# Expert outputs added to the tokens in DRAM by scatters, in place of a results memory and two combining passes

## The chip, the cores and the metric

The kernel runs on one core of one Trainium2 chip. The metric is the device time of one execution in microseconds (us); the profiler also gives the span of one profiled execution, from its first instruction to its last, and every row below is from that execution. PE is TensorE, DVE VectorE, ACT ScalarE, POOL GpSimd, and SP the engine that issues the plain transfers.

## What is computed

The input is 8192 tokens of 128 float32 values (32 sequences of 256). Three residual steps follow one another, each on the layer-normalized tokens:

```
x = x + 0.5 * ffn(layernorm(x))        # first mixture of experts
x = x + attention(layernorm(x))        # causal linear attention, 16 heads of 8
x = x + 0.5 * ffn(layernorm(x))        # second one, same weights

def ffn(x):                            # x: 8192 x 128
    top_v, top_i = top_k(x @ gate_w, 2)            # 8 experts, 2 per token
    top_p = softmax(top_v)
    expert_out = sum over the 2 experts of top_p * (silu(x @ Wg[e]) * (x @ Wu[e])) @ Wd[e]   # inner 352
    shared = (silu(x @ Sg) * (x @ Su)) @ Sd                                                   # inner 176
    return expert_out + shared
```

## The kernel before

The tokens stay in SBUF in `X` as 16 groups of 512 tokens (`NG` = 16, `NJ` = 4 tiles of 128). The program has five phases, with a barrier (`phase_end`, L250 to 252: every engine drains, adds to `s_phase` and waits for all) between them.

Phase 1, the first FFN stage (0 to about 212 us): for each group DVE chooses two experts per token and a place for each choice (`choose`, `place`), ACT turns the margin of the two logits into the softmax weights (`words`, written to `PR`), POOL scatters the normalized row of each token twice to the DRAM memory `routed` by indirect DMA (`scatter`, L463, 8 of 128 rows for each group), PE and DVE compute the shared expert and add it to `X` (`shared_add`, L1147). In the last group DVE makes the block tables (`tables`): which expert and which rows each of the 72 blocks of 256 routed rows has (`eb`, `row_i`). SP writes rows of padding behind each expert's rows (`pads`).

Phase 2, the expert stage (212 to 475 us): 72 blocks, sorted by expert. SP loads a block's rows (`load_block`, four buffers `xe`); PE turns them and multiplies (`block_gate_up`, then `block_down` two blocks later); ACT applies silu (L649) and makes the high half of the hidden values (L654); DVE multiplies (L1198), makes the low half (L1055), copies the turned rows (L1203) and computes for each row a place in the results memory (L1205). ACT (`results`) copies the places to `eidx` (L662) and evacuates the 256 outputs from PSUM to `ey` (L663); both have two buffers, so that ACT waits there until the transfer of two blocks earlier has landed (`s_results[u]`) and POOL has gone on (`s_carrier`). POOL (`results`) waits for ACT, runs a one-element instruction (L469, `carrier`) and issues two indirect DMAs of 128 rows of 512 bytes (L471) to `expert_results`, which has a row for each token and choice. Rows of padding fall outside of the bounds.

Phase 3, the attention stage with the second FFN's routing (475 to 1037 us): a software pipeline over the groups (`streams`), in which every engine's order is written out by hand. For each group SP loads the two result rows of its tokens into `Y` (`load_results`, L382), ACT multiplies them by `PR` (`weigh`, L631), POOL adds them to `X` (`combine`, L492 and a drain at L493, between `outer(m + 1, 1, 1)` and `row_low`), and DVE takes the moments (`moments(1, m + 3)`, L1077) after a wait for `s_combined`. For the first two groups DVE does all of it (`combine_first`, L1242, with drains L1245). POOL's other work in a step is the outer products of the keys and values (`outer`, L485, four of them), two low halves (`low`, L478) and the 8 scatters of the group before (L463). `deviations` (L1087 to L1098) on DVE starts each step; ACT's `norm_high` (L551, L611) waits for it, and POOL's `low` (L478, `xa`) for ACT.

Phase 4, the expert stage again (1037 to 1298 us). Phase 5, the last stage (1298 to 1341.5 us): SP loads the results (`load_last`, L386), ACT weighs one of two (`weigh_last`, L639), DVE weighs the other and adds both (`combine_last`, L1253 and L1257), and SP stores the group to `out` (`store`, L403).

## Time and profile before

| What | Value |
|---|---|
| time, median of 3 runs | 1346.89 us (1346.51 to 1347.3) |
| time of the profiled execution | 1343.22 us |
| its span | 1341.5 us |
| busy shares of the span: PE, DVE, POOL, ACT | 75%, 71%, 63%, 50% |
| mean granted TensorE clock | 0.904 of full speed |
| indirect DMAs of POOL: of results, of routed rows | 288, 256 |

The span is what the rows describe; the time of the same execution is 1.72 us longer, and the median of the unprofiled runs 3.67 us above that. A busy share is a mean over stages with different limits, so each stage has to be read by itself. "Idle before" in a row is the time that its engine stood still right before it, and what ended it.

### The profile page before, as it was taken

Reading aid. Unit: us, or ns where it says so; the run is one execution under the profiler, and the core shown is the slowest. Engines: PE = TensorE matmul, PEld = TensorE weight load, DVE = VectorE, ACT = ScalarE, POOL = GpSimd, SP = SyncE. Lnnn points to the kernel's source line nnn. Section 1 sums busy time; section 2 is a strip of 40 time slices with the busy share of each in tenths; the row PEclk is TensorE's granted clock in tenths of the full one; section 3 lists DMA queues with packets and bytes.
Section 4 is the critical chain, followed back from the end, with each engine's and each line's share of the span. In section 5 each row is a group of like instructions: output and inputs, shape, how many; then the busy total and the mean of one; then the engine's idle time right before and its main releaser. Section 6 shows DMA issues by size and latency. Waiting matters only on the chain. (4 is left out here: it accounts for less than half of the span.)

```text
span 1341.5 us, 31846 instructions
## 1 busy us (share of the span) xinstructions
PE 1011.2 (75%) x8972; PEld 752.0 (56%) x8973; DVE 945.8 (71%) x2439; ACT 665.4 (50%) x1459; POOL 842.0 (63%) x876
## 2 busy tenths in 40 slices
PE   2656656999999827787788877888853999999940
PEld 1333335888888714444444444454432888888840
DVE  6777674666666536688888888888873566666647
ACT  5456542555555522455555555554431455555535
POOL 3577673777777723367677777777635477777750
PEclk9799897999999958789999999999985999999975
DMA  9311132222222120010011111100003222222229
GB/s 276 78 47 52 47 80 62 74 75 76 76 75 76 39 63 16 16 33 32 32 32 32 47 32 34 37 20 20 17 17 71 68 78 77 72 76 77 70 73 318
DMA packets 103321, 86.79 MB, mean 65 GB/s; under 512 B 13717, under 2 KB 95055, under 8 KB 103278
## 3 DMA queue, kind: packets, MB, share of 16 engines
q1 hardware_dynamic: 85870, 52.41, 15.1%
q0 software_dynamic: 17408, 33.87, 7.7%
q8 instruction: 19, 0.31, 0.1%
q14 instruction: 24, 0.20, 0.1%
HBM read 45.01 MB, written 43.30 MB: 66 GB/s over the span
## 5 line engine op out<-in xcount | busy, mean ns | idle before, releaser
L471 POOL DMA_INDIRECT expert_results<-ey,eidx x288 | 286.7, 995 | 79.4 <-issue 78.8
L463 POOL DMA_INDIRECT routed_rows<-row,idx x256 | 251.6, 983 | 73.6 <-issue 70.2
L1055 DVE SCALAR_TENSOR_TENSOR ehT<-eh,ehT 128x768 f16<-128x768 f32 x144 | 138.0, 958 | 161.7 <-ACT ehT L654 161.7
L771 PE MATMUL PSUM<-eT,WGU 128*128 128x256 f16 x864 | 237.1, 274 | 0.0
L772 PE MATMUL PSUM<-eT,WGU 128*128 128x256 f16 x864 | 237.0, 274 | 0.0
L773 PE MATMUL PSUM<-eT,WGU 128*128 128x256 f16 x864 | 237.0, 274 | 0.0
L649 ACT ACTIVATE esil<-PSUM 128x768 f32<-128x768 f32 x144 | 116.7, 810 | 242.2 <-PE PSUM L773 242.2
L874 PE MATMUL PSUM<-space,upto 128*128 128x320 f32 (+1 forms) x384 | 171.2, 562 | 13.0 <-DVE prod L1269 13.0
L771 PE MATMUL PSUM<-WD,ehT 128*128 x864 | 159.5, 220 | 16.1 <-issue 9.9
L773 PE MATMUL PSUM<-WD,ehT 128*128 x864 | 157.7, 220 | 0.0
L772 PE MATMUL PSUM<-WD,ehT 128*128 x864 | 157.6, 220 | 0.0
L485 POOL TENSOR_TENSOR space<-qk,val 128x1152 f32<-128x1152 f32 x64 | 138.4, 2175 | 18.9 <-DVE qk L1262 18.6
L1198 DVE SCALAR_TENSOR_TENSOR eh<-PSUM,esil 128x768 f32<-128x768 f32 x144 | 136.9, 951 | 7.8 <-ACT esil L649 7.8
L469 POOL TENSOR_TENSOR carrier<-ones 128x1 f32<-128x1 f32 x144 | 71.8, 498 | 92.1 <-ACT ey L663 91.9
L874 PEld LDWEIGHTS PSUM<-space,upto 128*128 128x128 f32 x384 | 80.8, 220 | 76.1 <-issue 65.3
L654 ACT ACTIVATE ehT<-eh 128x768 f16<-128x768 f32 x144 | 120.3, 835 | 3.5 <-DVE eh L1198 3.5
L551 ACT ACTIVATE xn<-X,shift,rstd 128x128 f32 (+1 forms) x128 | 52.5, 482 | 118.7 <-DVE shift L1098 118.7
L1269 DVE TENSOR_TENSOR prod<-PSUM,qk 128x1152 f32<-128x1152 f32 x64 | 86.6, 1353 | 33.7 <-PE PSUM L874 29.2
L771 PEld LDWEIGHTS PSUM<-WD,ehT 128*128 128x128 f16 x864 | 84.6, 98 | 27.5 <-issue 25.8
L478 POOL TENSOR_TENSOR xa<-xn,xa 128x512 f16<-128x512 f32 x16 | 18.5, 1157 | 115.8 <-ACT xa L611 115.8
L1272 DVE TENSOR_REDUCE space<-prod 128x144 f32<-128x1152 f32 x64 | 86.6, 1353 | 6.2 <-issue 0.5
L773 PEld LDWEIGHTS PSUM<-eT,WGU 128*128 x864 | 85.0, 98 | 10.5
(192 smaller groups left out, 2440.1 us busy)
## 6 DMA issues: line engine op xcount, KB each, us to landing
xe<-routed_rows SPq DMA_DIRECT2D x144, 130.0 KB, 2.2
space<-expert_results SPq DMA_DIRECT2D x64, 256.0 KB, 3.4
expert_results<-ey,eidx POOLq DMA_INDIRECT x288
X<-in_L_attn_x_dram SPq DMA_DIRECT2D x16, 256.0 KB, 5.0
routed_rows<-row,idx POOLq DMA_INDIRECT x256, 2.3
out_dram<-X SPq DMA_DIRECT2D x16, 256.0 KB, 4.5
routed_rows<-pad_rows SPq DMA_DIRECT2D x24, 130.0 KB, 6.0
space<-in_L_ffn_Wg_dram SPq DMA_DIRECT2D x1, 1408.0 KB, 8.5
```

The costliest lines, as they stand in the source:

```text
L463: pool.indirect_dma_start(routed, bass.IndirectOffsetOnAxis(ap=idx[u][:, k, j:j + 1], axis=0), row[u][:, j, :], None).then_inc(s_scattered ...
L471: pool.indirect_dma_start(result, bass.IndirectOffsetOnAxis(ap=eidx[u][:, h:h + 1], axis=0), ey[u][:, h, :], None, bounds_check=K * T - 1, ...
L485: pool.tensor_tensor(kv[:, q, a, :].rearrange("p (h j i) -> p h j i", h=HEADS, j=VD), k4, v4, ALU.mult).then_inc(s_outer, 1)
L649: act.activation(esil[u][:, :], PSUM[:, 1536 * u:1536 * u + 768], ACT.Silu, scale=2.0 ** -(SX + SWT)).then_inc(s_block_silu, 1)
L654: act.activation(ehT[u][:, 0, :, :], eh32[u][:, :].rearrange("p (c t) -> p c t", c=NC), ACT.Copy).then_inc(s_block_high, 1)
L771: pe.matmul(dst, a[0], b[0], start=start, stop=False)
L772: pe.matmul(dst, a[0], b[1], start=False, stop=False)
L773: return pe.matmul(dst, a[1], b[0], start=False, stop=stop)
L874: mm = pe.matmul(PKV[:, lo:hi], upto[:, :], kv[:, q, a, lo:hi], start=True, stop=(a == 0))
L1055: return dve.scalar_tensor_tensor(out=dst, in0=src, scalar=float(2 ** scale), in1=high, op0=ALU.mult, op1=ALU.subtract)
L1198: dve.scalar_tensor_tensor(out=eh32[u][:, :], in0=PSUM[:, at:at + NC * BLK], scalar=2.0 ** (SH - SX - SWT), in1=esil[u][:, :], op0=ALU.mul ...
L1269: dve.tensor_tensor(prod[:, a, :].rearrange("p (h j i) -> p h j i", h=HEADS, j=VD), PKV[:, :].rearrange("p (h j i) -> p h j i", h=HEADS, j ...
```

## The change

The results memory with a row for each token and choice goes. Instead there is `mixed_tokens`, 8192 rows of 128 values. In phase 1 SP stores each group of `X`, the shared expert already in it, to `mixed` (in the second FFN: to `out`); the last two of the 16 stores come after `pads`, and SP waits for all of them ahead of the barrier. In the expert stages ACT scales each output row by its token's softmax weight as it evacuates it (one instruction for each half of 128 rows, where there was one for both), and POOL's indirect DMAs add the rows to `mixed` or `out` (`compute_op=ALU.add`). The weight travels with the routed row (132 words instead of 130: token, first expert, share and step), and DVE makes the block's weights (`shares`) from it in `block_in`.

Two experts add to the same token's row, so a scatter of one expert may not run beside one of another. Before each block POOL also waits for `s_cleared`, which SP increments: `clear` waits on `s_results` until the results of the block before have landed if the expert changes there, and otherwise only until an earlier block's have. The counts come from `tables` (three more DVE instructions with drains). SP does this between its loads of blocks, five blocks behind the load.

In the attention stage SP loads the groups of `X` back from `mixed` (16 loads of 256 KB, two in flight, no wait for a compute engine); `weigh`, `combine`, `combine_first` and their waits go, and DVE's moments wait for the load. The last stage, with its barrier, its loads, sums and stores, goes: POOL waits at the end for the landing of the last scatters.

```diff
-WORDS = 130
+WORDS = 132
+TOKEN, FIRST, SHARE, STEP = D, D + 1, D + 2, D + 3
+UNIT = 0.5 * 2.0 ** -(SH + SWT)
+CLEAR = 6
...
+            def clear(f):
+                def step(m, v):
+
+                    if not isinstance(m, int) or m > 0:
+                        count = sp.value_load(clear_i[0:1, bass.ds(m, 1)], min_val=16 * HALVES, max_val=16 * HALVES * NBLK)
+                        sp.wait_ge(s_results[(v + 1) % 2], count)
+                    sp.sem_inc(s_cleared, 1)
+                return step
+
+            def blocks(f):
+                load, check = load_block(f), clear(f)
+                for m in range(CLEAR):
+                    load(f * NBLK + m, m % XE)
+                check(0, 0)
+                with sp.Fori(0, (NBLK - CLEAR - 2) // XE) as i:
+                    for b in range(XE):
+                        load(i * XE + (f * NBLK + CLEAR + b), (CLEAR + b) % XE)
+                        check(i * XE + (b + 1), (b + 1) % XE)
...
+            def load_mixed(g, u):
+
+                if not isinstance(g, int) or g > 1:
+                    sp.wait_ge(s_X[u], (g - u) * (16 // 2))
+                sp.dma_start(X3(g), mixed[bass.ds(g * GT, GT), :].rearrange("(j p) d -> p j d", p=P)).then_inc(s_X[u], 16)
+
+            def store(f, g):
+
+                sp.wait_ge(s_shared_added, g + (f * NG + 1))
+                sp.dma_start((out if f else mixed)[bass.ds(g * GT, GT), :].rearrange("(j p) d -> p j d", p=P), X3(g)).then_inc(s_mixed, 16)
...
             for f in range(2):
+                if f:
+                    pairs(sp, 0, NG, load_mixed)
+                stores(f)
                 pads(f)
+                for g in range(NG - 2, NG):
+                    store(f, g)
+                sp.wait_ge(s_padded, 16 * (E * (f + 2)))
+                sp.wait_ge(s_mixed, 16 * NG * (f + 1))
                 phase_end(sp, 2 * f + 1)
-                fours(sp, f * NBLK, (f + 1) * NBLK, load_block(f))
-                phase_end(sp, 2 * f + 2)
+                blocks(f)
                 if f == 0:
-                    pairs(sp, 0, NG, load_results)
+                    phase_end(sp, 2)
...
             def results(n, u):
 
                 pool.wait_ge(s_block_results, n + 1)
+                pool.wait_ge(s_cleared, n + 1)
                 pool.tensor_tensor(carrier[:, u:u + 1], ones32[:, 0:1], ones32[:, 0:1], ALU.mult).then_inc(s_carrier, 1)
                 for h in range(HALVES):
-                    pool.indirect_dma_start(result, bass.IndirectOffsetOnAxis(ap=eidx[u][:, h:h + 1], axis=0),
-                                            ey[u][:, h, :], None, bounds_check=K * T - 1, oob_is_err=False
+                    pool.indirect_dma_start(out if ffn[0] else mixed, bass.IndirectOffsetOnAxis(ap=eidx[u][:, h:h + 1], axis=0),
+                                            ey[u][:, h, :], None, bounds_check=T - 1, oob_is_err=False, compute_op=ALU.add
                                             ).then_inc(s_results[u], 16)
...
-                        if ready and not (isinstance(m, int) and m in (-2, NG - 3)):
-                            combine(m + 3, 1 - u)
...
-                act.activation(ey[u][:, :, :], PE_Y[:, 0:BLK].rearrange("p (h d) -> p h d", h=HALVES), ACT.Copy,
-                               scale=0.5 * 2.0 ** -(SH + SWT)).then_inc(s_block_results, 1)
+                for h in range(HALVES):
+                    last = act.activation(ey[u][:, h, :], PE_Y[:, h * D:(h + 1) * D], ACT.Copy,
+                                          scale=shares[:, cols(n - ffn[0] * NBLK, HALVES, h, 1)])
+                last.then_inc(s_block_results, 1)
...
-                dve.scalar_tensor_tensor(out=places[:, cols(m, HALVES)], in0=xe[v][:, :, WORDS - 1], scalar=eb[:, bass.ds(m, 1)],
-                                         in1=xe[v][:, :, WORDS - 2], op0=ALU.not_equal, op1=ALU.add).then_inc(s_block_places, 1)
+                dve.scalar_tensor_tensor(out=shares[:, cols(m, HALVES)], in0=xe[v][:, :, FIRST], scalar=eb[:, bass.ds(m, 1)],
+                                         in1=xe[v][:, :, STEP], op0=ALU.not_equal, op1=ALU.mult)
+                dve.tensor_copy(places[:, cols(m, HALVES)], xe[v][:, :, TOKEN])
+                dve.drain()
+                dve.tensor_tensor(shares[:, cols(m, HALVES)], shares[:, cols(m, HALVES)], xe[v][:, :, SHARE], ALU.add).then_inc(s_block_places, 1)
...
                 if ready and not (isinstance(m, int) and m == NG - 3):
-                    dve.wait_ge(s_combined, m + 4)
+                    dve.wait_ge(s_X[1 - u], (m + 3 - (1 - u)) * (16 // 2) + 16)
                     moments(1, m + 3)
...
-            combine_first(0)
+            dve.wait_ge(s_X[0], 16)
             moments(1, 0)
             streams_of(dve, streams)
             phase_end(dve, 3)
             experts(1)
-            phase_end(dve, 4)
-            with dve.Fori(0, NG // LAST) as i:
-                for u in range(LAST):
-                    combine_last(i * LAST + u, u)
```

## Rows read from the trace of the kernel before

**Rows 1.** Windows by stage: PE, PEld, DVE, ACT, POOL busy us; clock, DMA share, GB/s.

```profile
530.00:963.00 433.00, 343.64 (x1913) 205.78 (x1911) 361.37 (x922) 225.42 (x498) 292.02 (x222) 0.93 0.09 29
...
1298.00:1341.50 43.50, 0.00 (x0) 0.00 (x0) 29.02 (x80) 20.44 (x64) 0.00 (x0) 0.50 0.91 290
```

**Rows 2.** Chain that ended last, around the fourth barrier: start, duration, what.

```profile
1295.55 2.12 DMA expert_results<-ey,eidx
...
1297.75 2.67 POOLq L251
```

**Rows 3.** Source line L403, the stores: issues with first and last start, landing.

```profile
L403 SPq DMA_DIRECT2D out_dram<-X x16: 381/396/405, 1306.4 to 1338.8; - x16
...
DMA to landing us min/median/max: 2.3/4.5/4.8
```

**Rows 4.** POOL's groups of instructions in the first expert stage (212 to 475 us).

```profile
L471 POOL DMA_INDIRECT expert_results<-ey,eidx x144 | 143.3, 995 | 39.5 <-issue 39.0
L469 POOL TENSOR_TENSOR carrier<-ones 128x1 f32<-128x1 f32 x72 | 36.0, 501 | 45.0 <-ACT ey L663 44.9
```

**Rows 5.** Waits in 215 to 470 us: waiter, releaser, total us, times, longest.

```profile
ACT esil L649 <- PE PSUM L773: 116.8, 72, 16.7
DVE ehT L1055 <- ACT ehT L654: 80.6, 72, 1.9
POOL carrier L469 <- ACT ey L663: 44.9, 66, 19.7
```

**Rows 6.** Timeline of POOL: end of one block of the first expert stage, start of the next.

```profile
344.73 0.98 POOL L471 DMA_INDIRECT expert_results<-ey,eidx  x1 [0.31 <-issue]
346.18 0.30 POOL L469 TENSOR_TENSOR carrier<-ones 128x1 f32<-128x1 f32 x1 [0.46 <-ACT ey L663]
```

**Rows 7.** Timeline of ACT: the same block's places, and those two blocks later.

```profile
342.14 0.19 ACT L662 ACTIVATE eidx<-places 128x2 uint32 x1
...
349.40 0.19 ACT L662 ACTIVATE eidx<-places 128x2 uint32 x1
```

**Rows 8.** Source lines L463, L471, L631 and L1205: durations in ns min/median/max.

```profile
L463 POOL DMA_INDIRECT routed_rows<-row,idx x256: 954/958/1839, 24.8 to 1029.6; - x128
L471 POOL DMA_INDIRECT expert_results<-ey,eidx x288: 982/997/1506, 227.5 to 1295.5; - x144
L631 ACT ACTIVATE space<-space,PR x112: 384/386/411, 499.5 to 903.5; 128x128 f32<-128x128 f32 x112
L1205 DVE SCALAR_TENSOR_TENSOR places<-xe,eb x144: 209/213/216, 215.5 to 1282.3; 128x2 f32 x136, 128x2 f32<-128x2 f32 x8
```

**Rows 9.** Timeline of POOL, one step of the attention stage.

```profile
701.45 1.27 POOL L492 TENSOR_TENSOR X<-X,space 128x512 f32 x1
...
707.25 4.30 POOL L485 TENSOR_TENSOR space<-qk,val 128x1152 f32<-128x1152 f32 x2
...
721.71 2.19 POOL L485 TENSOR_TENSOR space<-qk,val 128x1152 f32<-128x1152 f32 x1
```

**Rows 10.** Timeline of DVE in the same step.

```profile
705.13 0.69 DVE L1262 SCALAR_TENSOR_TENSOR qk<-expo,PSUM 128x512 f32<-128x512 f32 x1 [0.39 <-ACT val L622]
...
722.15 1.79 DVE L1087 TENSOR_SCALAR var<-mv 128x8 f32<-128x8 f32 x1
```

**Rows 11.** DVE's groups in 530 to 963 us.

```profile
L1087 DVE TENSOR_SCALAR var<-mv 128x8 f32<-128x8 f32 x14 | 19.0, 1359 | 1.1
...
L1077 DVE BATCH_NORM_STATS2 stats<-X 128x6 f32 (+1 forms) x108 | 23.5, 280 | 6.3 <-issue 3.5 <-POOLq L493 2.2
```

**Rows 12.** Timeline of DVE at the attention stage's start.

```profile
478.52 2.36 DVE L1242 SCALAR_TENSOR_TENSOR X<-space,PR,X 128x128 f32<-128x128 f32 x8 [3.31 <-DMA space<-expert_results]
481.00 0.88 DVE L1077 BATCH_NORM_STATS2 stats<-X 128x6 f32<-128x128 f32 x4
```

**Rows 13.** Chain at the attention stage's end: POOL's drain at the barrier.

```profile
1032.85 3.33 POOLq L251
```

**Rows 14.** Timeline of DVE: its last instruction of the attention stage.

```profile
1031.33 0.69 DVE L1147 SCALAR_TENSOR_TENSOR X<-PSUM,X 128x512 f32<-128x512 f32 x1 [2.86 <-PE PSUM L773]
```

More of the change, by code:

```diff
@@ L54 @@
 PHASES = 5
-LAST = 4
+CLEAR = 6
 XE = 4
@@ L171, in macaron @@
         ticket = sb("ticket", [P, ROWS_AHEAD])
-        Y = [reused("p (j k d) -> p j k d", j=NJ, k=K, d=D) for u in range(2)]
-        YL = [space[:, u * K * GT:(u + 1) * K * GT].rearrange("p (j k d) -> p j k d", j=NJ, k=K) for u in range(LAST)]
         xa = sb("xa", [P, 2, NJ, D], F16)
@@ L373, in load_block, with stores @@
                 return step
-            def results(g, h):
-                return result[bass.ds(g * (GT * K) + h * (GT * K // 2), GT * K // 2), :].rearrange("(j p k) d -> p j k d", p=P, k=K)
-            def load_results(g, u):
-                wait(sp, s_combined, g - 1)
-                for h in range(2):
-                    sp.dma_start(Y[u][:, 2 * h:2 * h + 2, :, :], results(g, h)).then_inc(s_Y[u], 16)
-            def load_last(g, u):
-                for h in range(2):
-                    sp.dma_start(YL[u][:, 2 * h:2 * h + 2, :, :], results(g, h)).then_inc(s_YL[u], 16)
+            def clear(f):
[14 more added lines that the diff above has]
+                        check(i * XE + (b + 1), (b + 1) % XE)
+                for m in range(NBLK - 2, NBLK):
+                    load(f * NBLK + m, m % XE)
+                    check(m - CLEAR + 1, (m - CLEAR + 1) % XE)
+                for m in range(NBLK - CLEAR + 1, NBLK):
+                    check(m, m % XE)
+            def load_mixed(g, u):
[5 more added lines that the diff above has]
+                sp.dma_start((out if f else mixed)[bass.ds(g * GT, GT), :].rearrange("(j p) d -> p j d", p=P), X3(g)).then_inc(s_mixed, 16)
+            def stores(f):
+                with sp.Fori(0, NG - 2) as g:
+                    store(f, g)
             sp.wait_ge(s_filled, 1)
@@ L486, in outer @@
                                    ).then_inc(s_outer, 1)
-            def combine(g, u):
-                pool.wait_ge(s_weighed, g - 1)
-                for k in range(K):
-                    pool.tensor_tensor(X3(g), X3(g), Y[u][:, :, k, :], ALU.add)
-                    last = pool.drain()
-                last.then_inc(s_combined, 1)
             def row_low(n, u):
@@ L597, in words @@
                 tanh(n)
-                act.activation(row[v][:, :, WORDS - 1], which[:, :, 0], ACT.Copy)
+                act.activation(row[v][:, :, FIRST], which[:, :, 0], ACT.Copy)
                 if not isinstance(n, int) or n >= ROWS_AHEAD:
-                    act.activation(row[v][:, :, WORDS - 2], row[v][:, :, WORDS - 2], ACT.Copy,
-                                   bias=float((2 if ffn[0] else ROWS_AHEAD) * K * GT))
+                    act.activation(row[v][:, :, TOKEN], row[v][:, :, TOKEN], ACT.Copy, bias=float((2 if ffn[0] else ROWS_AHEAD) * GT))
                 act.drain()
-                pr = PR[:, cols(g, NJ * K)].rearrange("p (j k) -> p j k", k=K)
-                for k in range(K):
-                    last = act.activation(pr[:, :, k], th[:, :], ACT.Copy, scale=0.5 - k, bias=0.5)
-                last.then_inc(s_row_words, 1)
+                act.activation(row[v][:, :, SHARE], th[:, :], ACT.Copy, scale=0.5 * UNIT, bias=0.5 * UNIT)
+                act.activation(row[v][:, :, STEP], th[:, :], ACT.Copy, scale=-UNIT).then_inc(s_row_words, 1)
             def norm_high(m):
@@ L713, in streams @@
                     words(n - 1, 1 - u, m - 1)
-                if ready and not (isinstance(m, int) and m in (-2, NG - 3)):
-                    weigh(m + 3, 1 - u)
                 if settle:
@@ L761, in _ @@
             experts(1)
-            phase_end(act, 4)
-            with act.Fori(0, NG // LAST) as i:
-                for u in range(LAST):
-                    weigh_last(i * LAST + u, u)
         @block.tensor
@@ L1416, in _ @@
             for u in range(2):
[L1417 to L1418 removed]
+                dve.tensor_scalar(row[u][:, :, TOKEN], row[u][:, :, TOKEN], float(-(T - 2 * GT)), None, ALU.add)
+            dve.wait_ge(s_X[0], 16)
             moments(1, 0)
```

77 lines of the change are left out of this document (20 added, 57 removed).

## The prediction

> **What bounds the kernel now.** I read the stages first. The last stage has no TensorE work at all: 43.5 us of loads, sums and stores with the DMA engines busy half of the time, and the attention stage is 433 us with DVE the busiest engine next to its waits [rows 1]. The chain at the end shows where the fourth expert scatter's data landed: 1295.55 + 2.12 = 1297.67, after which POOL drains and everything of the last stage follows [rows 2]. The last store is issued at 1338.8 and lands at best 2.3 later, at 1341.1, so the span closes 0.4 us behind the last landing [rows 3].
>
> In an expert stage the reader should look at POOL. Its own work is (143.3 + 39.5 + 36.0) / 72 = 3.04 us for each block: two indirect DMAs, the gaps to issue them and the carrier [rows 4]. It waits for ACT for 44.9 us, of which 19.7 are the stage's start, so (44.9 - 19.7) / 71 = 0.35 for each block; ACT waits for PE's products for (116.8 - 16.7) / 71 = 1.41, and DVE for ACT for 80.6 / 72 = 1.12 [rows 5]. So a block takes 3.39 us, PE sets that, and POOL comes second with only 0.35 us to spare. That margin decides this prediction.
>
> A buffer's way round is the other margin. A block's second indirect DMA starts at 344.73 [rows 6]; with the 2.12 of the chain it lands at 346.85. The block's places were copied at 342.14, so 4.71 us pass to the landing, and the same buffer is wanted two blocks later, 349.40 here and 2 x 3.39 = 6.78 in the mean [rows 7]: 2.07 us to spare.
>
> **The change, part by part.**
>
> The last stage goes. From the landing at 1297.67 to the span's end there are 43.8 us [rows 2]; after the change 0.4 us of closing remain, and whatever later an adding transfer lands (call it D, 0.8 below): -42.6. If POOL's drain of 2.67 remains at the end, -40 [rows 2].
>
> The scatters add. No row shows an adding transfer, so two costs are bounded. The issue on POOL: from nothing more than the 0.997 of the same instruction to twice that, since each row is now named for a read and for a write. The nearest rows are two kinds of the same instruction: the routed scatter without a bounds check takes 0.958, the result scatter with one 0.997 [rows 8]; work for each of 128 rows was worth 0.04. I take 0.05 more for each, x = 0.05, and 0.05 for the second wait: 2 x 0.05 + 0.05 = 0.15 of the 0.35 to spare, cost nothing, covered by PE. Without cover it is 0.15 x 144 = 22 us. The rule that speaks against this: the Trainium skill, "Collectives: The Full Stack", section "The bandwidth ceiling: the fold count and why AG ≠ RS ≠ AR", has an add inside a DMA emit two read descriptors where a copy emits one, and "GPSIMD Engine Reference", section 4, has one of a pair of cores write the read descriptors; by that the issue could near twice its length, which is the first rival. No run here shows it.
>
> The landing: D lies between 0 and one more trip as long as the part of the 2.12 behind the issue, 2.12 - 0.98 = 1.14 [rows 2, 6]; I take 0.8 of it, because the read of the destination has to come back first, and keep 2.12, a whole transfer more, for the range. At the first expert stage's barrier this costs +0.8.
>
> The change of expert adds a wait: POOL's next block starts only when the last one has landed and SP has passed it on. 346.85 + D + about 0.15 against a start at 345.71 + 0.35 = 346.06 without it [rows 5, 6]: 1.0 + D late, 14 times (8 experts, two stages). Behind it on POOL only the next blocks queue. The next landing is then late by 1.0 + 2D = 2.6. ACT has 2.07 minus its own longer work (below, 0.40) = 1.67, plus what is left of its idle time for PE, 1.41 - 0.40 = 1.0: 2.67 of cover. I count 0.2 for each, +3; with the cover gone 14 x 1.8 = 25. Blocks of the same expert wait for older landings that SP sees before POOL comes to them. SP's loads stand behind these checks, but five blocks ahead of use: a held check leaves about two blocks, 6.8 us, for a load.
>
> ACT evacuates in two instructions with a scale from memory. The nearest row is such an instruction at 0.386 [rows 8] against 0.37 for the old one: at most +0.40 a block, hidden under the 1.41 of waiting for PE (58 us if it were not). DVE gets two small instructions and a drain in `block_in`, about 0.21 each by the places' row [rows 8], 0.5 together, hidden under the 1.12 before the low half (72 us if not).
>
> The attention stage. POOL's two additions and drain go: from 701.45 until its next low half and then the pair of outer products at 707.25 [rows 9]. Those outer products need DVE's features, done at 705.13 + 0.69 = 705.82 [rows 10]. So POOL was 1.43 late there; with 0.06 for the handover 1.37 can go. Does DVE feel it? Behind the outer products POOL issues eight scatters and then the outer product that ends at 721.71 + 2.19 = 723.90 [rows 9], and DVE's first step of the deviations, 722.15 to 723.94, ends with it [rows 10]: DVE is held there until POOL lets go, and the deviations start the next step of every engine. So the loop features, outer products, scatters, outer product, deviations shortens by 1.37 in each of 13 steps: -17.8. Bounds: if only DVE's wait for `combine` goes, -2.2; if that, its 3.5 of "issue" and the whole of the 19.0 us in that instruction went, -24.7 [rows 11]. ACT's `weigh` and the loads of `Y` lie beside this and save nothing.
>
> The stage's start: DVE's weighted sums of the first group, 478.52 to 481.00, precede everything [rows 12]: -2.5. The second group's stand in idle time.
>
> The ends of phases 1 and 3. POOL's drain ends at 1032.85 + 3.33 = 1036.18 [rows 13]. The last store needs DVE's last addition, 1031.33 + 0.69 = 1032.02 [rows 14], which three more table instructions with drains delay by 0.9 (three of 0.2 and a drain each), and lands 2.3 to 4.5 later [rows 3]: 1035.2 to 1037.4. So 0 to 1.2 at each of two barriers; I take +1 together.
>
> Sum: -42.6 + 0.8 + 3 - 17.8 - 2.5 + 1 = -58.1 on the span of 1341.5: 1283.4. The execution's own time was 1343.22, 1.72 above its span: 1285.1. The median shown, 1346.89, is 3.67 above that: **1289 us**.
>
> **The rivals.**
>
> POOL's issue becomes the bound (the other side). Place: L471 in both expert stages. Beyond the margin each block costs 2x + 0.05 - 0.35, and the 14 waits for a landing then come through at 1.8, 25 us. From a base of 1286 (1289 without the 3), the kernel is no faster than before from 144 (2x - 0.30) + 25 = 61, x = 0.275: an indirect DMA of 1.27 instead of 1.00. At half more (x = 0.5): 144 x 0.70 + 25 = 126, **1412**. At twice: 144 x 1.69 + 25 = 268, **1554**. For it: the margin is thin and the row is touched twice. Against it: 128 checks cost 0.04.
>
> POOL a little over its margin (x between 0.15 and 0.275): **1311 to 1347**, still faster.
>
> The landing holds ACT. The way round is 4.71 + 0.40 + D for two blocks, so from D = 1.67 each block costs half of the excess; at D = 2.12 that is 144 x 0.22 = 32, 14 x 3.1 = 43 for the changes, and 2.6 at the two ends: 1286 + 78 = **1364**, slower. For it: nothing shows D; against it: it would need almost twice the trip behind the issue.
>
> The attention stage doesn't speed up, because another wait takes the place of DVE's hold (features wait for ACT there already, 0.39 [rows 10]): 17.8 - 2.2 less gain, **1305**.
>
> **How the numbers follow.** POOL within its margin, landings within theirs: 0.45, of these a quarter with no gain in the attention stage. Its own range is 1276 (attention at -24.7, D and the store ends at nothing) to 1311 (attention at -2.2, the drain at the end, the stores at 2.4, D 1.14). POOL a little over: 0.13. POOL over the break-even: 0.30, half of it beyond 1430. ACT held by landings: 0.08. Unnamed, either sign: 0.04. A measurement can tell about 0.2%, 2.7 us, from no change. Faster: 0.45 + 0.13 + 0.01 = 0.59; same: 0.03, from the crossing at x = 0.275; slower: 0.38. The range 1268 to 1430 leaves out the far half of the POOL case and little else, some 0.18.
>
> **What would show it.** In the profile after: no instruction behind the last scatter's landing; L471's mean (up to 1.15 right, from 1.27 wrong) and POOL's wait for ACT in the expert stage (still there, or gone and ACT and PE waiting instead); a block's 3.39 us; ACT's wait for the landing of results; the first step of the deviations at about 0.3 to 0.9 instead of 1.36 in the mean, and the attention stage's 433 us about 18 shorter; whether the barriers of phases 1 and 3 wait for a store. An indirect DMA that got longer for adding is what would make the prediction wrong.

## The result

The changed kernel takes 1410.9 us (median of 9 runs, 1403.6 to 1424.1) against 1346.7 for the kernel before (10 runs on the same chips, 1340.4 to 1350.5): a ratio of 1.049 (95% interval 1.0456 to 1.0524), slower. The forecast was 1289. The time lies inside the range of 1268 to 1430, but on the side that the range held for the rivals: the first of them, POOL's issue as the new bound, is what happened.

The stages first, of the kernel after (the columns are those of [rows 1]; the stretches are the first expert stage, the attention stage, and the second expert stage with the end; the profiled execution took 1419.41 us with a span of 1417.6):

```profile
214.00:552.00 338.00, 268.20 (x2880) 225.78 (x2880) 184.46 (x432) 158.53 (x360) 267.07 (x216) 0.94 0.41 54
552.00:1096.00 544.00, 401.92 (x2240) 239.78 (x2240) 424.96 (x1126) 225.49 (x460) 303.65 (x242) 0.90 0.11 34
1096.00:1417.00 321.00, 263.94 (x2880) 224.00 (x2880) 186.06 (x432) 160.39 (x360) 256.20 (x216) 0.95 0.42 57
```

Between the first loads of each stage, the first expert stage went from 262.9 to 338.4 us (+75.6), the attention stage from 562.1 to 543.8 (-18.3), the second expert stage from 260.7 to 321.4 (+60.7, the closing behind the last landing included), and the last stage's 43.8 are gone. So both gains came, and 136 us of expert stages stand against them. POOL is busy for 267 of 338 us there, more than any engine but PE.

POOL's instructions tell why. First the two groups of the first expert stage, after, which answer to [rows 4]; then the two source lines of the adding scatters (durations in ns, min/median/max), which answer to [rows 8]:

```profile
L491 POOL DMA_INDIRECT mixed_tokens<-ey,eidx x144 | 233.6, 1622 | 36.9 <-issue 35.8 <-SPq L382 0.9
L489 POOL TENSOR_TENSOR carrier<-ones 128x1 f32<-128x1 f32 x72 | 68.2, 947 | 35.6 <-ACT ey L655 20.7 <-SPq L382 15.0
```

```profile
L491 POOL DMA_INDIRECT mixed_tokens<-ey,eidx x144: 1558/1567/2351, 230.5 to 547.1; - x144
L491 POOL DMA_INDIRECT out_dram<-ey,eidx x144: 1562/1567/2338, 1111.9 to 1411.9; - x144
```

A scatter that adds holds POOL for 1.567 us in the median, one that writes 0.997. The carrier's rows went from 0.50 to 0.95 in the mean, but each now starts beside the end of the scatter before it: POOL is busy for 267.1 us, only 33.5 more than its scatters' 233.6, where the carriers took 36.0 before. And POOL no longer waits for ACT: the waits of the first expert stage, after, which answer to [rows 5], have one wait of 20.7, the stage's start; ACT's wait for PE has fallen from 116.8 to 32.4, and what waits now is ACT for a buffer whose scatter has not landed, and PE for ACT behind it.

```profile
ACT eidx L653 <- DMA mixed_tokens<-ey,eidx: 69.7, 34, 4.4
PE PSUM L758 <- ACT ey L655: 49.0, 54, 3.2
ACT esil L640 <- PE PSUM L760: 32.4, 20, 17.4
POOL carrier L489 <- ACT ey L655: 20.7, 1, 20.7
POOL carrier L489 <- SPq L382: 15.0, 9, 2.0
```

The last row is the change of expert, POOL waiting for SP's `s_cleared`. Between such changes POOL issues without a pause. Its rows tell the whole growth of the stage: 90.3 more in the scatters, 15.9 more for SP, 24.2 less for ACT, 2.5 less in the carriers and 3.5 less in the gaps, 76 in all. Two blocks of its timeline, after (the answer to [rows 6]), and DVE's low half in the same stretch:

```profile
330.40 1.57 POOL L491 DMA_INDIRECT mixed_tokens<-ey,eidx  x1 [0.16 <-issue]
332.27 1.57 POOL L491 DMA_INDIRECT mixed_tokens<-ey,eidx  x1 [0.31 <-issue]
333.28 1.39 POOL L489 TENSOR_TENSOR carrier<-ones 128x1 f32<-128x1 f32 x1
334.83 1.57 POOL L491 DMA_INDIRECT mixed_tokens<-ey,eidx  x1 [0.16 <-issue]
...
339.27 1.57 POOL L491 DMA_INDIRECT mixed_tokens<-ey,eidx  x1 [0.16 <-issue]
```

```profile
333.68 0.96 DVE L1041 SCALAR_TENSOR_TENSOR ehT<-eh,ehT 128x768 f16<-128x768 f32 x1 [1.83 <-ACT ehT L645]
```

A block takes 4.43 us here (330.40 to 334.83) instead of 3.39; that is also the mean of the stage, while its shortest blocks take 3.8. The carrier's end, 333.28 + 1.39 = 334.67, falls together with the end of DVE's low half, 333.68 + 0.96 = 334.64: POOL's one-element instruction seems to be held by it; the run without the carrier, below, tells what that costs.

The landing itself, from the chain of the kernel after, which answers to [rows 2]:

```profile
349.89 2.75 DMA mixed_tokens<-ey,eidx
...
1411.92 1.58 POOL out_dram L491
```

The instruction is 1.58 long, so the data of this scatter, the last ahead of a change of expert, lands 2.75 - 1.58 = 1.17 us behind it; for the last scatter before the change it was 1.14. At the end the last scatter, 1411.92 + 2.75, would land at 1414.7, and the span closes 2.9 us later.

### The profile page after: what moved, and what is told of

It is laid out like the page before. It is cut to its first block, busy times and chain, and to the rows that moved or that the text cites. A ratio compares the mean times of both kernels' runs of the same rounds, so it can differ in the third digit from the quotient of the medians.

```text
span 1417.6 us, 32987 instructions
## 1 busy us (share of the span) xinstructions
PE 1047.5 (74%) x8972; PEld 761.1 (54%) x8973; DVE 945.6 (67%) x2637; ACT 651.4 (46%) x1427; POOL 961.3 (68%) x849
## 3 DMA queue, kind: packets, MB, share of 16 engines
q0 software_dynamic: 49664, 34.15, 17.1%
## 4 chain that ended last, share of the span: by engine, by line
issue 23%; POOL 19%; PE 17%; DVE 15%; ACT 7%; DMA 7%; DVEq 6%; SPq 2%; ACTq 2%; POOLq 1%
POOL mixed_tokens L491 8%; POOL out_dram L491 7%; PE PSUM L861 5%; DMA out_dram<-ey,eidx 3%; DMA mixed_tokens<-ey,eidx 3%; POOL carrier L489 3%; PE PSUM L758 2%; PE PSUM L760 2%; PE PSUM L759 2%; PE PSUM L863 2%; DVE prod L1241 2%; ACT xn L562 2%; DVEq L1266 2%; DVE var L1073 2%; DVEq L1091 1%
## 5 line engine op out<-in xcount | busy, mean ns | idle before, releaser
L482 POOL DMA_INDIRECT routed_rows<-row,idx x256 | 252.0, 984 | 73.6 <-issue 69.7
L491 POOL DMA_INDIRECT mixed_tokens<-ey,eidx x144 | 233.6, 1622 | 36.9 <-issue 35.8
L491 POOL DMA_INDIRECT out_dram<-ey,eidx x144 | 231.4, 1607 | 35.7 <-issue 32.8
L758 PE MATMUL PSUM<-eT,WGU 128*128 128x256 f16 x864 | 240.9, 279 | 0.0
L758 PE MATMUL PSUM<-WD,ehT 128*128 x864 | 177.0, 225 | 86.1 <-ACT ey L655 83.3
L759 PE MATMUL PSUM<-eT,WGU 128*128 128x256 f16 x864 | 240.4, 278 | 0.0
L760 PE MATMUL PSUM<-eT,WGU 128*128 128x256 f16 x864 | 240.0, 278 | 0.0
L861 PE MATMUL PSUM<-space,upto 128*128 128x320 f32 (+1 forms) x384 | 165.7, 546 | 12.5 <-DVE prod L1241 10.9
L489 POOL TENSOR_TENSOR carrier<-ones 128x1 f32<-128x1 f32 x144 | 128.1, 889 | 67.1 <-ACT ey L655 41.7
L759 PE MATMUL PSUM<-WD,ehT 128*128 x864 | 171.4, 225 | 0.0
L760 PE MATMUL PSUM<-WD,ehT 128*128 x864 | 170.6, 224 | 0.0
L653 ACT ACTIVATE eidx<-places 128x2 uint32 (+1 forms) x144 | 29.4, 204 | 271.2 <-issue 137.8
L861 PEld LDWEIGHTS PSUM<-space,upto 128*128 128x128 f32 x384 | 77.8, 211 | 73.3 <-issue 59.5
```

Of the source, the lines that this page charges most:

```text
L482: pool.indirect_dma_start(routed, bass.IndirectOffsetOnAxis(ap=idx[u][:, k, j:j + 1], axis=0), row[u][:, j, :], None).then_inc(s_scattered ...
L489: pool.tensor_tensor(carrier[:, u:u + 1], ones32[:, 0:1], ones32[:, 0:1], ALU.mult).then_inc(s_carrier, 1)
L491: pool.indirect_dma_start(out if ffn[0] else mixed, bass.IndirectOffsetOnAxis(ap=eidx[u][:, h:h + 1], axis=0), ey[u][:, h, :], None, bound ...
L758: pe.matmul(dst, a[0], b[0], start=start, stop=False)
L759: pe.matmul(dst, a[0], b[1], start=False, stop=False)
L760: return pe.matmul(dst, a[1], b[0], start=False, stop=stop)
```

## The experiments

Each difference is against the kernel named; the kernel before ran beside every timed one, with medians of 1344.4 to 1345.0.

**The add alone taken out of the kernel after.**

```
-... bounds_check=T - 1, oob_is_err=False, compute_op=ALU.add
+... bounds_check=T - 1, oob_is_err=False
```

> The changed kernel with one word taken out: the scatters write their rows to the tokens' memory instead of adding them, so this kernel leaves out the adding of the expert outputs; every wait, buffer, handover between experts and instruction of DVE and ACT stays. Theory 1 (an adding indirect DMA takes POOL 1.57 us to issue instead of 1.00, and POOL becomes the bound of the expert stages): L491 falls back to about 1.0, a block to about 3.4 us, both expert stages to about 263 us, the time to about 1285 (1411 less 75 and 58, the lengthening of the two expert stages; my forecast with POOL inside its margin was 1289). Theory 2 (waits for landings: two buffers of results, or handovers between experts): nearly nothing changes, 1390 to 1411. Theory 3 (the carrier and the scatters collide with DVE's instructions, of which there are more now): part of it goes, 1300 to 1350.

Measured: 1287.6 us (1283.4 to 1290.4), ratio 0.956 (0.9533 to 0.9594). Its POOL groups in the first expert stage:

```profile
L491 POOL DMA_INDIRECT mixed_tokens<-ey,eidx x144 | 146.1, 1015 | 51.1 <-issue 48.4 <-SPq L382 2.7
L489 POOL TENSOR_TENSOR carrier<-ones 128x1 f32<-128x1 f32 x72 | 20.2, 281 | 49.0 <-ACT ey L655 34.3 <-SPq L382 14.5
```

One word of the program carries 123 us. With it gone, everything else of the change, the stores, the scaling in ACT, SP's counts and the waits at the changes of expert, gives the forecast's 1289 within 2 us. Part of that is luck: the profiled span is 1288.7 where the forecast's sum had 1283.4, and this kernel's median lies below its profiled execution (1290.4), where the sum added 3.67. The 14.5 + 2.7 us of waiting for SP are still there, yet the stage takes 265.0 against 262.9 before: they are covered, since POOL is again ahead of PE (it waits for ACT in 43 blocks).

**The add alone put into the kernel before.**

```
+            for r in range(K * T // BLK):
+                sp.dma_start(result[r * BLK:(r + 1) * BLK, :]..., pad_rows[:, :, 0:D]).then_inc(s_zeroed, 16)
...
-... bounds_check=K * T - 1, oob_is_err=False
+... bounds_check=K * T - 1, oob_is_err=False, compute_op=ALU.add
```

> The kernel before with adding scatters alone: its results memory is set to zero by plain transfers in the first stage and the scatters add into it, each to a row of its own, so there is no handover between experts, no scaling in the evacuation and no new instruction of DVE; all combining and the last stage stay. It leaves out the clearing between the two expert stages, so that the second stage's rows hold both sums. Theory 1 (issue on POOL): L471 about 1.57, a block 3.8 to 4.3 us instead of 3.39, the time 1347 plus 60 to 130, 1407 to 1477. Theory 2, handovers part: no change, 1345 to 1355. Theory 2, buffers part (an adding transfer lands late): also slower, but with L471 at about 1.0.

Measured: 1455.4 us (1452.1 to 1458.4), ratio 1.081 (1.0783 to 1.0845).

```profile
L475 POOL DMA_INDIRECT expert_results<-ey,eidx x288: 1558/1567/2287, 231.9 to 1410.8; - x144
```

The same 1.567, with no wait for another expert's landing anywhere. The loss of 110 us is 0.77 a block, where 2 x 0.57 less the margin of 0.35 gives 0.79. Its first expert stage takes 321.9 us, +59.0 over before; the kernel after has +75.6, and its waits for SP there are 15.0 + 0.9 = 15.9. So two terms, the issue and the changes of expert, give the growth of the first stage. They are not good to a few us: in the second stage the same sum is 55.3 + 13.2 = 68.5, where 57.8 were measured up to the last landing.

**Four buffers in place of two, in the kernel after.** ACT's 69.7 us of waiting for landings could have been the bound, rather than a sign of it.

```
-        ey = [sb(f"ey{u}", [P, HALVES, D]) for u in range(2)]
+        ey = [sb(f"ey{u}", [P, HALVES, D]) for u in range(4)]
...
-                wait(act, s_carrier, n - 1)
+                wait(act, s_carrier, n - 3)
```

> The changed kernel with four buffers of results and places instead of two, each with a semaphore of its own, so that ACT waits for the landing of four blocks earlier. Theory 1 (POOL's issue is the bound): ACT's 260 us of waits for landings in the expert stages shrink, but the blocks keep their length, 1395 to 1415. Theory 2, buffers part: the waits were the bound, the expert stages fall towards 263 to 290 us each, the time to 1285 to 1330. Handovers stay in both.

Measured: 1408.2 us (1406.7 to 1409.2), ratio 1.047 (1.0442 to 1.0495): within the spread of the kernel after.

```profile
ACT esil L640 <- PE PSUM L762: 161.3, 72, 18.7
PE PSUM L898 <- DMA xe<-routed_rows: 44.1, 12, 6.8
POOL carrier L489 <- ACT ey L655: 20.1, 1, 20.1
```

In its waits of the first expert stage POOL still waits for ACT only once, at the start. ACT's wait for landings went, and it reappears as PE's wait for rows and ACT's for PE. POOL stays the engine that has no other to wait for: ACT and PE waited on its pace, with two buffers and with four.

**No carrier instruction, in the kernel after**: the semaphore is increased by POOL's sequencer.

```
-                pool.tensor_tensor(carrier[:, u:u + 1], ones32[:, 0:1], ones32[:, 0:1], ALU.mult).then_inc(s_carrier, 1)
+                pool.sem_inc(s_carrier, 1)
```

> The changed kernel with POOL's carrier (one element by one element, L489) replaced by a bare increment of its semaphore, which touches no memory. In the changed kernel's trace a carrier takes 0.89 us in the mean and its end coincides with the end of DVE's low half (334.67 and 334.64). Theory 1 with the collision (theory 3): the block falls from 4.2 to about 3.75, two scatters of 1.57 and two gaps of 0.30, so 0.45 x 144 = 65 less: about 1346. Theory 1 without it (the scatter itself has to wait for DVE in the carrier's place, or the carrier is covered by the scatter's own end): 1395 to 1411. Theory 2: no change, 1411.

Measured: 1390.0 us (1383.6 to 1395.4), ratio 1.032 (1.0279 to 1.0361), 21 us less than the kernel after. Both theories missed: 65 us less were expected if the held carrier cost all of its length, none or little if it cost nothing. Its timeline shows blocks of 3.8 to 3.9 us:

```profile
329.81 1.56 POOL L491 DMA_INDIRECT mixed_tokens<-ey,eidx  x1 [0.30 <-issue]
331.68 1.56 POOL L491 DMA_INDIRECT mixed_tokens<-ey,eidx  x1 [0.30 <-issue]
333.59 1.56 POOL L491 DMA_INDIRECT mixed_tokens<-ey,eidx  x1 [0.35 <-issue]
...
337.50 1.56 POOL L491 DMA_INDIRECT mixed_tokens<-ey,eidx  x1 [0.48 <-issue]
```

Two scatters of 1.56 with 0.30 before each are 3.72, already more than the 3.39 at which PE sets the pace. The held carrier was worth 21 / 144 = 0.15 a block, and without it the kernel stays slower than before. It gave less than its length because POOL now waits for ACT again, 37.9 us in the first expert stage instead of 20.7.

**Fewer rows in a scatter**: half of the rows, adding in the first expert stage and writing in the second; then 32 and 96 rows, both adding.

```
-... ap=eidx[u][:, h:h + 1] ... ey[u][:, h, :]
+... ap=eidx[u][0:64, h:h + 1] ... ey[u][0:64, h, :]
```

> The changed kernel with indirect DMAs of 64 rows instead of 128, adding in the first expert stage and writing in the second; it leaves out the other half of the rows, and the adding of the second stage. It measures the disputed cost by itself: with 128 rows a scatter takes 1.57 us adding and 1.00 writing. If the 0.57 of difference belongs to the rows (4.5 ns for each), the difference at 64 rows is 0.28; if it belongs to the instruction, it is 0.57 again. If a scatter's whole length belonged to the rows, 64 rows would take 0.78 adding and 0.50 writing.

> The kernel after, with adding scatters of 32 rows in the first expert stage and of 96 in the second; the other rows of a block are left out. If the instruction's length is a fixed part of 1.24 us and 2.5 ns for each row, as 64 and 128 rows have it, then 32 rows take 1.32 us and 96 take 1.49. If the adding costs by rows after all and 64 rows stood on a threshold, 32 rows are near or below 1.2.

Measured: 1323.0 and 1342.7 us, of one execution each, which say little of the rest of the kernel. The two source lines of the first, then the two of the second:

```profile
L491 POOL DMA_INDIRECT mixed_tokens<-ey,eidx x144: 1400/1404/2177, 231.5 to 514.1; - x144
L491 POOL DMA_INDIRECT out_dram<-ey,eidx x144: 904/904/1602, 1074.2 to 1317.3; - x144
```

```profile
L491 POOL DMA_INDIRECT mixed_tokens<-ey,eidx x144: 1309/1317/1972, 231.8 to 500.2; - x144
L491 POOL DMA_INDIRECT out_dram<-ey,eidx x144: 1413/1416/2179, 1061.3 to 1334.3; - x144
```

Adding takes 1.317, 1.404, 1.416 and 1.567 us for 32, 64, 96 and 128 rows; writing 0.904 and 0.997 for 64 and 128. Adding costs 0.50 more at 64 rows and 0.57 more at 128. Had it been a price of the rows, half of the rows would have cost half of it. Most of it is a price of the instruction: from 0.50 and 0.57 a straight line leaves, by estimate, 0.43 at no row. For the whole adding instruction the line through 32 and 128 rows has 2.6 ns a row and 1.23 us at no row. 96 rows, at 1.416, lie 0.07 below that line, so the rows' part isn't quite straight.

**The attention stage: only the combining's work taken out, in the kernel before.**

```
-                for k in range(K):
-                    pool.tensor_tensor(X3(g), X3(g), Y[u][:, :, k, :], ALU.add)
-                    last = pool.drain()
...
+                pool.tensor_tensor(carrier[:, u:u + 1], ones32[:, 0:1], ones32[:, 0:1], ALU.mult)
```

> The kernel before without POOL's two additions in the attention stage: one element by one element and one drain stand in their place, every wait and load and ACT's weighing stay; it leaves out the combining of 14 of the 16 groups. Theory A (the attention stage's loop goes through POOL's outer products and scatters, which start 1.37 us earlier in 13 steps): the stage falls from 562 us by 15 to 20, the time to about 1328. Theory B (the changed kernel's gain there comes from the weighing, the loads or the first group's sums that are gone, all of which stay here): 0 to 3 us less, 1342 to 1347.

Measured: 1334.0 us (1324.5 to 1335.4), ratio 0.990 (0.9862 to 0.9931). The attention stage takes 549.7 instead of 562.1 us, -12.4, somewhat less than the 15 to 20 expected. So two thirds of the change's -18.3 are POOL's two additions; the first group's sums (2.5 forecast) and what else went with the loads of results make up the rest, which no run separates. POOL's outer pair now follows DVE's features, as forecast:

```profile
706.93 4.30 POOL L485 TENSOR_TENSOR space<-qk,val 128x1152 f32<-128x1152 f32 x2 [2.25 <-DVE qk L1260]
```

**The combining placed earlier, in the kernel before**, ahead of the low half `xa`, where POOL waits 5.27 us for ACT in each step.

```
                         if attend:
                             outer(m + 1, 1, 0)
+                        if ready and not (isinstance(m, int) and m in (-2, NG - 3)):
+                            combine(m + 3, 1 - u)
                         if ready:
                             low(m + 2, xa[:, 1, :, :], 1, xa[:, 0, :, :], s_attn_high, s_attn_low)
                         if attend:
                             outer(m + 1, 1, 1)
-                        if ready and not (isinstance(m, int) and m in (-2, NG - 3)):
-                            combine(m + 3, 1 - u)
```

> The kernel before, whole, with POOL's combine moved up by three places in each step: ahead of the low half that waits for ACT, into POOL's 5.3 us of idle time, where it stood behind the second outer product. Theory A: POOL reaches the later outer products 1.37 us earlier in each step as if the additions were gone, and DVE's moments find them done: the attention stage 12 to 18 us shorter, 1329 to 1335. Rival: the additions now lie beside DVE's deviations, whose first instruction is held by POOL, and hold them longer: up to 4 us in each of 13 steps, 1345 to 1400.

Measured: 1367.8 us (1365.7 to 1371.4), ratio 1.017 (1.0154 to 1.0195), slower; its attention stage takes 583.0 us instead of 562.1. The idle time of POOL was not free: DVE's deviations run in it, and they are held. POOL first, then DVE:

```profile
699.71 1.27 POOL L492 TENSOR_TENSOR X<-X,space 128x512 f32 x1
701.82 1.26 POOL L492 TENSOR_TENSOR X<-X,space 128x512 f32 x1 [0.83 <-issue]
```

```profile
699.36 1.67 DVE L1087 TENSOR_SCALAR var<-mv 128x8 f32<-128x8 f32 x1
...
701.83 1.27 DVE L1096 SCALAR_TENSOR_TENSOR rstd<-newton,rstd 128x8 f32<-128x8 f32 x1
```

Instructions of 0.17 us end with POOL's additions, at 701.0 and 703.1.

**The outer product that holds the deviations, moved, in the kernel before.** It is the one at the end of [rows 9]. First ahead of the eight scatters, then between the fourth and the fifth:

```
-                        if attend:
-                            outer(m + 1, 1, 0)
...
                             outer(m + 2, 0, 1)
+                            outer(m + 2, 1, 0)
                         if settle:
```

```
-                        if attend:
-                            outer(m + 1, 1, 0)
...
+                        between = (lambda: outer(m + 2, 1, 0)) if ready else None
                         if settle:
-                            scatter(m + (NG - 1), 1 - u)
+                            scatter(m + (NG - 1), 1 - u, between)
+                        elif ready:
+                            between()
...
                                                 row[u][:, j, :], None).then_inc(s_scattered[u], 16)
+                    if between and k == 0:
+                        between()
```

> The kernel before, with one instruction moved in POOL's order of the attention stage: the outer product that stood behind the eight scatters and held the deviations' first step (1.79 us where 0.3 would do) now stands ahead of the scatters, behind the other two outer products of its step. Nothing is left out. Theory A (the hold is part of the loop that sets the attention stage, as the prediction said of the combining): the first step of the deviations falls from 1.36 us in the mean to about 0.4, the loop shortens by about 1.0 to 1.4 in each of 13 steps, and the kernel gets 13 to 19 us faster, about 1330. Rival B (POOL's outer product only takes its time from other DVE instructions, those that divide and add behind the features): the first step of the deviations is short, DVE comes to it 1 to 1.5 us later, and the time stays within 4 us of before.

> As the run before it, but the outer product stands between the fourth and the fifth of the eight scatters, where DVE waits 1.09 us for PE in the step that was read. Nothing is left out. Theory A: faster by 13 to 19 us, as the order ahead of all scatters, and by up to 1 us for each step more if that order makes DVE's division wait. Rival B: within 4 us of before.

Measured: 1340.7 us ahead of the scatters (1338.8 to 1343.5; ratio 0.998, 0.9965 to 0.9987), and **1317.5 us between them** (1315.9 to 1321.9; ratio 0.981, 0.9794 to 0.9835), faster than both kernels of this case, though it leaves nothing out. DVE in a step of the first:

```profile
711.82 1.91 DVE L1280 TENSOR_TENSOR space<-space,rden 128x512 f32<-128x512 f32 x1
...
723.66 0.17 DVE L1086 TENSOR_SCALAR var<-mv 128x8 f32<-128x8 f32 x1
```

The hold went from the deviations (1.79 before, 0.17 now) to the division (0.69 before, 1.91 now): the rival's prediction, within its 4 us. In the second, POOL and then DVE:

```profile
706.04 2.18 POOL L487 TENSOR_TENSOR space<-qk,val 128x1152 f32<-128x1152 f32 x1
```

```profile
706.76 1.36 DVE L1272 TENSOR_TENSOR prod<-PSUM,qk 128x1152 f32<-128x1152 f32 x1 [1.24 <-PE PSUM L877]
...
711.66 0.23 DVE L1090 TENSOR_SCALAR var<-mv 128x8 f32<-128x8 f32 x1
```

The outer product now falls on DVE's wait for PE and on a product that reads PSUM, which takes its usual 1.36 beside it. Nothing is held. The attention stage takes 536.5 us instead of 562.1, a step 29.0 in the mean instead of 30.9. The hold itself, 1.36 in the mean [rows 11] where 0.17 would do, explains about 1.2 of these 1.9 us; the rest is not traced.

**The order that gained, put beside other edits.** The first kernel has it together with the earlier combining, both in the kernel before; the second has it in the kernel after. The edit of both is the one just shown, and the first has besides:

```
+                        if ready and not (isinstance(m, int) and m in (-2, NG - 3)):
+                            combine(m + 3, 1 - u)
                         if ready:
                             low(m + 2, xa[:, 1, :, :], 1, xa[:, 0, :, :], s_attn_high, s_attn_low)
                         if attend:
                             outer(m + 1, 1, 1)
-                        if ready and not (isinstance(m, int) and m in (-2, NG - 3)):
-                            combine(m + 3, 1 - u)
```

> The kernel before with two edits of POOL's order in the attention stage: the outer product between the fourth and the fifth scatter (which alone took 1344.4 to 1317.5), and the combining ahead of the low half xa (which alone took 1345 to 1368, as it stood beside the deviations). Nothing is left out. Theory A: the scatters now end at 713.2 in a step whose deviations ran from 711.66 to 714.6, so the combining's 3.4 us end at about 716.6, before the low half is wanted at 717.16; it meets only the end of the deviations, the outer pair follows the features 1.3 us sooner, and 13 x 1.3 = 17 us go: about 1300. Rival B: the combining still meets the deviations' small steps and the shared expert's products, which stand on the path, and the attention stage gets longer by 10 to 20 us: 1328 to 1338.

> The kernel after (scatters that add, no combining in the attention stage), with the outer product between the fourth and the fifth scatter. Nothing is left out. The attention stage of the kernel after took 543.8 us, with a first step of the deviations of 342 ns in the median. If the combining's removal had already taken away the same stall, this order gives at most 5 us: 1406 or more. If the two are separate, the stage gets shorter by about 13 x 1.4 = 18 us, to 526, and the time falls to about 1393.

Measured: 1361.3 us for the first (1359.0 to 1363.1; ratio 1.012, 1.0099 to 1.0145) and 1424.7 for the second (1420.3 to 1429.5; ratio 1.061, 1.0569 to 1.064). Both expectations missed, the first beyond its rival's 1338, the second by losing 14 us against the kernel after where at least a small gain was expected. A row of DVE from each, with POOL's outer product of the same stretch at 689.99 + 2.19 in the first and 804.13 + 2.18 in the second:

```profile
689.61 2.63 DVE L1122 TENSOR_TENSOR chosen<-pick 128x32 f16<-128x32 f32 x1
```

```profile
803.51 2.90 DVE L1103 TENSOR_TENSOR pick<-expert_no,which 128x64 f32<-128x64 f32 x1
```

These two take 0.19 and 0.23 us when undisturbed; one or the other is held like this in 12 steps of the first kernel and in 10 of the second. Where nothing stands ahead of POOL's outer pair, the pair starts earlier against DVE's work, and "after the fourth scatter" then falls on the choice of experts instead of the gap. The place that gave 27 us is right for one timing of the step. That accounts for 6.7 of the second kernel's 14 us over the kernel after (attention stage 550.5 against 543.8); its expert stages together are no longer (657.2 against 659.8), so the other half is not explained. The stages are those of the profiled executions, which are only 3.2 apart (1422.6 and 1419.4), and the kernel after spreads over 20 us by itself.

## Why the prediction was wrong, step by step

**The step that failed** is one term of the sum: "I take 0.05 more for each, x = 0.05". It measured 0.57. The row that I leaned on, 0.04 for a bounds check over 128 rows, is the price of another kind of work; it did not bound this one. The measurement lies a little more than halfway to the far end, twice the length, and well beyond the break-even that the text worked out, 0.275. The mechanism built on that margin held: beyond 0.35 a block POOL sets the pace, and the changes of expert come through. Put into the rival's own sum, x = 0.57 gives 1286 + 144 (1.14 - 0.30) + 25 = 1432. In the profiled execution the blocks cost 107 instead of 121 (the 136 less the waits for SP) and the waits 29 instead of 25, and the median lies 8.5 below that execution, where before it lay 3.7 above.

The rule weighed there, the Trainium skill's "Collectives: The Full Stack", section "The bandwidth ceiling: the fold count and why AG ≠ RS ≠ AR", leaned the right way: two read descriptors where a copy has one. The instruction became 1.57 times as long, not twice. Read as a price by row it would have halved with 64 rows, and the measurement (0.50 against 0.57) decides that it did not.

**The landing, D = 0.8**: measured 0.03 where POOL pauses behind the scatter (1.17 against 1.14), which is the place that the sum used it for. In the steady run it is larger. First the adding scatters of the kernel with four buffers (L491), then the writing scatters of routed rows before (L463), from issue to landing:

```profile
DMA to landing us min/median/max: 2.7/3.3/4.5
DMA to landing us min/median/max: 2.3/2.3/9.7
```

Less the instruction's own 1.57 and 0.96, that is about 1.7 against 1.3 in the median, so D was near 0.4 there, half of the 0.8. The rival in which landings hold ACT did not occur by itself: four buffers changed nothing.

**The last stage, -42.6**: it is gone, with no instruction behind the last scatter, and 2.9 us of closing instead of 0.4 + D; the bound of -40 that was named for a remaining drain is what came. The prediction's first paragraph has the DMA engines busy half of the time there; the 0.50 in that row is the granted clock, and the DMA share is 0.91 [rows 1]. Nothing in the sum used it.

**The change of expert, 14 waits**: in the kernel after 25.5 + 3.6 = 29 us, 2.1 each, where 1.8 was the price without cover. With the add taken out they are covered, as forecast.

**ACT's second instruction and DVE's two more**: hidden as forecast, by the run without the add. ACT's pair takes 0.62 together instead of 0.37.

**The attention stage, -17.8 - 2.5**: -18.3 in the kernel after, -20.4 without the add (541.7). The size was right within 2 us, and so was the loop of its reason: the outer pair follows the features, and the step is shorter by about 1.2, where 1.37 was counted. A step of the kernel after, POOL and then DVE, which answers to [rows 9, 10]:

```profile
773.73 4.30 POOL L505 TENSOR_TENSOR space<-qk,val 128x1152 f32<-128x1152 f32 x2 [3.31 <-DVE qk L1234]
...
788.22 2.18 POOL L505 TENSOR_TENSOR space<-qk,val 128x1152 f32<-128x1152 f32 x1
...
803.37 4.30 POOL L505 TENSOR_TENSOR space<-qk,val 128x1152 f32<-128x1152 f32 x2 [3.30 <-DVE qk L1234]
```

```profile
788.35 2.08 DVE L1073 TENSOR_SCALAR var<-mv 128x8 f32<-128x8 f32 x1
```

A step takes 29.64 us. But the sign that was to show it, a first step of the deviations at 0.3 to 0.9 in the mean, was wrong. Over the loop, after:

```profile
L1073 DVE TENSOR_SCALAR var<-mv 128x8 f32<-128x8 f32 x15 | 20.4, 1361 | 1.1
```

The mean is 1.36 as before: steps of 0.2 to 1.0 stand among steps in which DVE is held by the outer product behind the scatters, as here (788.35 + 2.08 = 790.43, the outer product's end being 790.40). The loop got shorter and kept its hold. That hold was worth more than the combining: in the kernel before, moving it into a gap gave 27 us.

**The ends of phases 1 and 3, +1**: at the third barrier the store is the last thing waited for, the chain of the kernel after showing DVE's addition, the store alone in 2.31, and SP going on [rows 13, 14]:

```profile
1092.18 0.70 DVE X L1133
...
1092.90 2.31 DMA out_dram<-X
...
1095.43 0.28 SPq L371
```

At the first barrier the next stage begins 2.0 later than before, but it varies by as much between kernels that have no such store (215.2 with only the combining's work out, against 212.0), so that part stays unmeasured.

## What to carry to other kernels

An operation that no row shows is to be priced against the margin it has to fit in: where the break-even lies inside the bounds, the chance of the far side follows from the bounds, not from the row that looks nearest. One run that takes a single word out, here the add, splits a large change into what it cost (123 us) and what it gained (57), and is the first to make. When one engine's idle time or order is to be used, look at what the other engine does at that very moment: in the steps shown, the same outer product held DVE for 1.2 to 2.7 us behind the scatters, ahead of them, and between them in one timing, and for next to nothing between them in another.

## What the runs showed of the hardware

- An indirect DMA that adds is 0.57 us longer on POOL than one that writes at 128 rows of 512 bytes, and 0.50 at 64. It also moves more packets: the software queue has 17408 before and 49664 after. Here 256 routed scatters x 32 + 288 x 144 is 49664, and the run with 32 and 96 rows has 31232 = 256 x 32 + 144 x (16 + 32) + 144 x (16 + 96): a packet for each row and 16 more, where a writing scatter has 32 at 64 rows and at 128.
- Its data lands 1.17 us behind the instruction against 1.14 where POOL pauses behind the scatter, and later than that in the steady run: about 1.7 in the median (four buffers) against 1.3 for the writing scatters of routed rows. No run tells why.
- POOL and DVE can hold each other for whole instructions. Several DVE instructions that read SBUF stood until POOL's outer product or addition was done (0.17 to 1.79, 0.17 to 1.67, 0.69 to 1.91, 0.19 to 2.63, 0.23 to 2.90), one that reads PSUM ran beside it in its usual 1.36 and a `TENSOR_REDUCE` of one SBUF tensor in its usual 1.35 (708.30, with the outer products ahead of the scatters), and POOL's one-element carrier stood until DVE's low half was done. The Trainium skill, "SBUF — State Buffer", section "SBUF: two separate sides", has the pair of ports that both use as a lock held for the whole instruction, against DVE instructions with two inputs in SBUF and against those in a two-port performance mode. The division, the choices and the low half have two, and the trace agrees. The deviations' first step reads one tensor and was held as well; it is a `tensor_scalar`, which the same section counts among the operations that can enter such a mode, and no run here shows the mode itself.
